# Causal layer: ten first-pass units of the second sequence among the first sequence's last two groups

## The chip, the cores and the metric

One Trainium2 chip, one core. The metric is the device time of one execution in microseconds, median of the runs shown.

## What is computed

Four layers follow each other. Each normalises `x` of shape (sequences, positions, 128), computes a branch `s` and a gate `g`, and sets `x = x + s * g`. Layer 0 is a selective scan with a mixture of eight experts; layer 1 is causal attention; layer 2 attention with rotary embeddings ("rope"); layer 3 attention with a distance bias. All have four sequences of 512 positions and 16 heads of 8. Only layer 1 and the start of layer 2 matter for the change:

```python
xn = _layernorm(x, axis=-1)
q, k, v = jnp.split(target @ w_qkv, 3, axis=-1)           # layer 1
scores = jnp.einsum("bhqd,bhkd->bhqk", q, k) * (1.0 / np.sqrt(HD))
scores = scores * causal - (1.0 - causal) * NEG
out = jnp.einsum("bhqk,bhkd->bhqd", softmax(scores), v)
x_ = out @ w_proj + b_proj + resid                        # then a layer norm: s
h = silu(xf @ w1[e]) * (xf @ w3[e])                       # experts, two of four a token
g = silu(sum_e cw[:, e] * (h @ w2[e]))
x = x + s * g
```

## The kernel before, in words

The kernel is written for each engine by hand. One list, `flow()`, gives the order of all steps; a step is `(what, layer, sequence, number)`. Every engine walks through the same list and takes the part of each step that is its own, so the list is the order on PE, on DVE, on ACT and in SyncE's DMA queue. Engines wait for each other by semaphores, each engine works strictly in the list's order. The list is made by small functions: `weave` puts lists among each other evenly, `placed` puts single steps at given fractions, `later` puts an item after the first two.

The steps of the causal layer, for one sequence:

- `q`: a head matmul (queries, keys; `queries_keys`, L1209), copied by ACT (L1675), split by DVE into three bf16 parts (`parts`, L2094 to L2097) and written to DRAM by SyncE (`part_out`, L2415). `ld` loads one group's stacks back (`causal_stack`, `quad_in`, L2419). A group is four heads; there are four groups.
- `a`, the first pass, 20 units (five a group): score matmuls of two or four heads into one of two PSUM slots (`scores_a`, mask L1250, scores L1267), and DVE's maximum over them (`maxima`, L2132, or L2124 for the unit of four heads). `mx` turns the maxima (L1275), DVE splits them (L2140, L2141), SyncE takes them to the stacks.
- `b`, the second pass, 20 units: score matmuls with the maxima taken off (`scores_b`, L1302 and L1322), into the same two slots in turn; ACT's `exp` (L1699) reads them. `pv` multiplies by the values (L1346), `bc` makes the denominators (L1355) and DVE scales the heads (L2150, L2152).
- `t` 0 to 3, the tail: turn (L1360), projection (L1366) with DVE's moments (L1812, L1816) and GpSimd's root, norm, combination with the gate (L2173 to L1942), and the next layer's normed and turned input (L1825, L1829, L1026).
- `f` and `dn`, 22 of each: one expert chunk, two matmuls (L1039, L1042), tanh on ACT (L1587), two DVE products (`gated` L1896, `hidden` L1902), and the down matmul (L1061) with DVE's weighted sum (L1924) at an expert's end.
- `gate`, `cw`: the routing.

The rope layer has the same, with other scores: `b` units 0 to 7 of a group are sums (L1312), which ACT reads in two `exp` with a sum (L1688); units 8 to 15 (L1316) are as above. Its head has four `q`, whose splits are longer (L2086 to L2088).

The first sequence's causal layer runs alone (`causal_alone`): first all `a` units woven with chunks 0 to 6, then the four groups of the second pass woven with chunks 9 to 21 and the second sequence's head. `causal_beside_rope(1)` then runs the second sequence's first pass beside the first sequence's tail and the rope layer's head, and its second pass beside the rope layer of the first sequence. The slot of each `a` or `b` unit is given in turn over the whole list (`slots`), whatever reads it:

```python
if what in ("a", "b"):
    last_slot = (last_slot + 1) % (3 if spare_banks else 2)
```

and SyncE's load of a group waits for the last second-pass unit of that group in the sequence before:

```python
sp.wait_ge(q[l, "b_ready"], NUB[l] * (b - 1) + quad_end(l, g))
```

Of the kernel before, what the change touches and what calls it, by code (L numbers as in the profile page):

```python
# [37 lines left out]
QUADS = NH // 4  # L38
# [312 lines left out]
def head_items(l, b):  # L351

    return [(what, l, b, n) for what, n in HEAD[l]]
# [136 lines left out]
def weave(*lists):  # L490

    at_ = [((2 * n + 1) / (2 * len(items)), k, n) for k, items in enumerate(lists) for n in range(len(items))]
    return [lists[k][n] for _, k, n in sorted(at_)]


def causal_group(b, g):

    u = [("b", 1, b, 5 * g + n) for n in range(5)]
    pv = [("pv", 1, b, 3 * g + n) for n in range(3)]
    return u[0:4] + pv[0:1] + u[4:5] + pv[1:3], ("bc", 1, b, g)  # L500


def rope_sums(b, g):

    return [("b", 2, b, 16 * g + n) for n in range(8)]


def rope_group(b, g):

    u = [("b", 2, b, 16 * g + 8 + n) for n in range(8)]  # L510
    pv = [("pv", 2, b, 4 * g + n) for n in range(4)]
    return u[0:4] + pv[0:1] + u[4:6] + pv[1:2] + u[6:8] + pv[2:4], ("bc", 2, b, g)


def later(items, item, n=2):

    return items[:n] + (item if type(item) is list else [item]) + items[n:]


def chunks(b, lo, hi):  # L520

    out = []
    for n in range(lo, hi):
        out += [("f", 1, b, n)] + [("dn", 1, b, n - 1)] * (n > 0)
    return out


def causal_alone():

    a = [("a", 1, 0, n) for n in range(20)]  # L530
    units = weave(a, chunks(0, 0, 7))
    early = [item for item in units if item[0] == "f"][:2]
    units = [item for item in units if item not in early]
    out = early + [("nm", 0, NB - 1, 0)] + units[:4] + [("tr", 0, NB - 1, 0)] + units[4:] + [("mx", 1, 0, 0)] + chunks(0, 7, 9)
    main, bc = [], None
    for g in range(QUADS):
        group, next_bc = causal_group(0, g)
        main += later(group, bc) if bc else group
        bc = next_bc
    head = head_items(1, 1)  # L540
    return out + weave(main, chunks(0, 9, 22), head[:4]) + [("dn", 1, 0, 21), bc] + [("ld", 1, 1, g) for g in range(3)]


def placed(main, *extras):

    out = []
    for n, item in enumerate(main):
        out.append(item)
        out += [e for at_, e in extras if e and n < at_ * len(main) <= n + 1]
    return out  # L550


def causal_beside_rope(b):

    c, p = b - 1, b - 2
    a = [("a", 1, b, n) for n in range(20)]
    tail1 = [("t", 1, b - 1, k) for k in range(4)]
    tail2 = [("t", 2, p, k) for k in range(4)] if p >= 0 else [None] * 4
    d = [("d2", 2, p, e) for e in range(4, E2)] if p >= 0 else [None] * 4
    head1, head2 = head_items(1, b + 1) if b + 1 < NB else [None] * 5, head_items(2, c)  # L560
    group, bc = rope_group(p, 3) if p >= 0 else ([], None)
    sums = rope_sums(p, 3) if p >= 0 else []
    out = [("ld", 1, b, 3), d[0]]
    out += placed(weave(a[0:4], chunks(b, 0, 1), sums[0:3]), (0.1, tail1[0]), (0.5, tail1[1])) + [d[1]]
    out += placed(weave(a[4:8], chunks(b, 1, 3), sums[3:8]), (0.3, tail1[2]), (1, tail1[3]))
    out += placed(weave(group, a[8:12]), *[(0.2 + 0.19 * n, item) for n, item in enumerate(head2[0:5])])
    out += [("ld", 2, c, 0), ("ld", 2, c, 1)] + later(weave(chunks(b, 3, 6), a[12:14]), bc, 1) + [("f", 1, b, 6), ("dn", 1, b, 5)]
    out += [d[2]] + later(a[14:16], ("v", 1, b, 0), 1) + [d[3]]
    out += weave(rope_sums(c, 0), chunks(b, 7, 9), a[16:20] + [("mx", 1, b, 0)])
    group, bc = rope_group(c, 0)  # L570
    out += placed(weave(chunks(b, 9, 10), group[:4]), (0.1, tail2[0]), (0.7, tail2[1])) + weave(group[4:], chunks(b, 10, 11))
    group, last = causal_group(b, 0)
    out += placed(later(weave(group, chunks(b, 11, 14), rope_sums(c, 1)), bc), (0.2, tail2[2]), (0.5, head2[5]), (0.9, head2[6]))
    group, bc = rope_group(c, 1)
    out += [("ld", 2, c, 2)] + placed(later(weave(group, chunks(b, 14, 16)), last), (0.1, tail2[3]), (0.3, ("mb0", 2, c, 0)),
                                      (0.5, ("mb1", 2, c, 0)), (0.75, ("u2", 2, c, 0)), (0.75, ("u2", 2, c, 1)))
    group, last = causal_group(b, 1)
    sums = rope_sums(c, 2)
    d = [("d2", 2, c, e) for e in range(4)]
    out += later(weave(group, sums[0:4], chunks(b, 16, 18)), bc) + d[0:1]  # L580
    group, bc = causal_group(b, 2)
    out += placed(later(weave(group[:4], sums[4:8]), last), (0.3, d[1]), (0.7, d[2]), (1, d[3]))
    out += placed(weave(group[4:], chunks(b, 18, 20)), (0.5, head1[0])) + [("ld", 2, c, 3)]
    group, last = rope_group(c, 2)
    out += placed(later(weave(group, chunks(b, 20, 22)), bc), (0.4, head1[1]), (0.75, ("u2", 2, c, 2)), (0.75, ("u2", 2, c, 3)))
    group, bc = causal_group(b, 3)
    out += placed(later(group, last), (0.5, ("dn", 1, b, 21))) + head1[2:4] + [bc]
    if b + 1 < NB:
        out += [("ld", 1, b + 1, g) for g in range(3)]
    return [item for item in out if item]  # L590
# [30 lines left out]
def flow():  # L621

    middle, tail = rope_alone()
    out = first_layer(head_items(1, 0)) + causal_alone()
    for b in range(1, NB):
        out += causal_beside_rope(b)
    return out + middle + last_layer(tail)
# [1922 lines left out]
```

## Time and profile before

| | us |
|---|---|
| median of 3 runs | 1806.19 (1805.27 to 1806.52) |
| profiled execution, its time | 1809.45 |
| profiled execution, its span | 1807.7 |
| PE busy in the span | 1508.9 (83%) |
| DVE busy | 1154.7 (64%) |
| ACT busy | 1075.8 (60%) |
| GpSimd busy | 191.9 (11%) |
| mean granted TensorE clock | 0.888 of full |
| DMA of a stack or of a part, issue to landing (median) | 2.4 |

Shares over the whole span are means over stages with different limits. The causal layer's stages lie between some 470 and 680 us, and are read one by one: a stretch in which one engine is busy all of the time has that engine as its limit, and one in which none is has its limit in waits. The granted clock of TensorE is a share of full speed, 1.00 being 2.4 GHz and 0.50 being 1.2 GHz; a mean between them is a mix of both.

### The profile page before, as it was taken

What the parts mean: (1) busy time and instruction counts of PE and PEld (TensorE: products, weight loads), DVE (VectorE), ACT (ScalarE), POOL (GpSimd) and SP (SyncE); (2) the same over time, 40 slices, a digit from 0 to 9 for tenths busy, and PEclk for the clock granted to TensorE, in tenths of its full rate; (3) what the DMA queues carried; (4) which work ended last, traced back from release to release, by engine and by line L of the source; (5) the groups of instructions that cost most, each with busy time, mean ns of one, the idle gap of its engine ahead of it and who ended that gap; (6) DMA issues with size and microseconds to landing.
All of it is one profiled execution on the core that took longest, in us unless ns stands there. A gap on an engine that the chain in (4) does not pass through costs nothing. (4 is left out here: it accounts for less than half of the span.)

```text
span 1807.7 us, 24122 instructions
## 1 busy us (share of the span) xinstructions
PE 1508.9 (83%) x8656; PEld 768.1 (42%) x8656; DVE 1154.7 (64%) x2283; ACT 1075.8 (60%) x1800; POOL 191.9 (11%) x151
## 2 busy tenths in 40 slices
PE   6999999998789679986889968888677778887887
PEld 3556556564445344442444424443233233322442
DVE  4989999999764863346653466432644758675623
ACT  5798787986024136654366543675376445777686
POOL 1333242332000000000000000000000000000103
PEclk9999999999699889897998978899666769898999
DMA  5423232353301030031200302000243151120102
GB/s 180 125 80 79 75 89 75 83 155 92 111 20 54 23 84 18 3 86 47 60 18 1 88 24 82 20 18 1 74 107 75 35 178 52 44 81 21 36 3 77
DMA packets 93912, 116.32 MB, mean 64 GB/s; under 512 B 10145, under 2 KB 74145, under 8 KB 93409
## 3 DMA queue, kind: packets, MB, share of 16 engines
q1 hardware_dynamic: 92432, 111.36, 21.9%
q0 software_dynamic: 1360, 3.41, 0.7%
q8 instruction: 70, 1.15, 0.3%
q14 instruction: 50, 0.40, 0.1%
HBM read 83.27 MB, written 31.46 MB: 63 GB/s over the span
## 5 line engine op out<-in xcount | busy, mean ns | idle before, releaser
L1699 ACT ACTIVATE scratch<-ps 128x1024 f32<-128x1024 f32 x288 | 286.8, 1021 | 184.1 <-PE ps L1322 72.0
L2132 DVE TENSOR_REDUCE neg_max<-ps 128x2 f32<-128x1024 f32 (+2 forms) x224 | 232.8, 1068 | 94.9 <-PE ps L1267 94.0
L1688 ACT ACTIVATE ps<-ps 128x512 f32<-128x512 f32 x256 | 150.1, 586 | 93.7 <-PE ps L1312 93.3
L1346 PE MATMUL ps<-scratch,values 128*32 128x512 f32 (+3 forms) x1344 | 175.1, 608 | 14.8 <-ACT scratch L1699 9.3
L1988 DVE TENSOR_TENSOR_SCAN scratch<-scratch 128x512 f32<-128x512 f32 x128 | 161.0, 1297 | 9.1 <-ACT scratch L1659 8.9
L1896 DVE SCALAR_TENSOR_TENSOR gated<-tanh,ps 128x512 f32<-128x512 f32 x88 | 60.4, 687 | 140.1 <-ACT tanh L1587 140.0
L1587 ACT ACTIVATE tanh<-ps 128x512 f32<-128x512 f32 x88 | 52.3, 595 | 159.2 <-PE ps L1039 159.0
L1074 PE MATMUL ps<-xnt,weights_even 128*128 128x512 f32 x256 | 127.2, 613 | 20.5 <-ACT hidden_shared L1570 9.5
L1039 PE MATMUL ps<-xnt,weights_odd 128*128 128x512 f32 x176 | 112.2, 724 | 0.0
L2313 POOL TENSOR_SCALAR variance_eps<-mean_var 128x4 f32<-128x4 f32 x20 | 5.3, 263 | 998.8 <-DVE mean_var L1816 998.8
L1042 PE MATMUL ps<-xnt,weights_odd 128*128 128x512 f32 x176 | 101.3, 660 | 10.4 <-DVE values L2114 10.4
L2145 DVE COPY head_out<-ps 128x512 f32<-128x512 f32 x48 | 33.0, 687 | 100.5 <-PE ps L1346 100.4
L1061 PE MATMUL ps<-weights_odd,hidden 128*128 128x128 f32 x640 | 95.0, 293 | 0.0
L1061 PEld LDWEIGHTS ps<-weights_odd,hidden 128*128 128x128 f32 x640 | 81.6, 198 | 29.8 <-issue 27.9
L1312 PE MATMUL ps<-scratch 48*128 48x512 bf16 x256 | 62.0, 456 | 35.5 <-ACT ps L1688 22.5
L1267 PE MATMUL ps<-scratch 52*128 52x256 bf16 (+7 forms) x704 | 89.7, 322 | 0.0
L1074 PEld LDWEIGHTS ps<-xnt,weights_even 128*128 128x128 f32 x256 | 48.1, 193 | 84.7 <-issue 53.1
L2350 POOL TENSOR_TENSOR weights_odd<-weights_odd,scratch 128x512 f32<-128x512 f32 x32 | 65.2, 2038 | 165.6 <-DVE scratch L1995 165.4
L1316 PE MATMUL ps<-scratch 48*128 48x512 bf16 x256 | 55.7, 437 | 30.4 <-DVE neg_max L2132 15.1
L1995 DVE TENSOR_TENSOR scratch<-scratch 128x512 f32<-128x512 f32 x128 | 80.8, 671 | 0.0
L2350 POOL TENSOR_TENSOR scratch<-scratch 128x512 f32<-128x512 f32 x32 | 61.0, 1907 | 132.7 <-DVE scratch L1995 132.6
L1111 PE MATMUL ps<-scratch,consts 128*128 128x512 f32 x128 | 67.5, 609 | 7.9 <-DVE scratch L1995 7.9
(328 smaller groups left out, 2852.8 us busy)
## 6 DMA issues: line engine op xcount, KB each, us to landing
scratch<-state_rows SPq DMA_DIRECT2D x64, 512.0 KB, 4.7
scratch<-parts_scratch SPq DMA_DIRECT2D x288, 96.0 KB, 2.4
parts_scratch<-weights_even SPq DMA_DIRECT2D x168, 128.0 KB, 2.4
weights_odd<-in_l SPq DMA_DIRECT2D x8, 519.5 KB, 6.7
weights_even<-in_l SPq DMA_DIRECT2D x1, 4096.0 KB, 16.2
weights_odd<-in_l SPq DMA_DIRECT2D x1, 4096.0 KB, 13.5
parts_scratch<-gated SPq DMA_DIRECT2D x15, 128.0 KB, 2.4
slots_scratch<-head_out SPq DMA_DIRECT2D x5, 256.0 KB, 5.1
```

Of the source, the lines that this page charges most:

```text
L1039: pe.matmul(ps[:, UP, :], W(l, "w1")[:, P * f:P * (f + 1)], tokens(b), start=True, stop=True)\
L1042: pe.matmul(ps[:, MI, :], W(l, "w3")[:, P * f:P * (f + 1)], tokens(b), start=True, stop=True)\
L1061: mm = pe.matmul(ps[:, YB, P * j:P * (j + 1)], buf[lo:lo + n, P * j:P * (j + 1)], W(l, "w2")[lo:lo + n, P * src:P * (src + 1)], start=(one ...
L1074: pe.matmul(ps[:, up_bank(0, n), :], W(0, "w1")[:, P * f:P * (f + 1)], tokens(n // NF[0]), start=True, stop=True).then_inc(q[0, "up_ready" ...
L1267: mm = pe.matmul(place(col + c0, c1 - c0), lhs, stack_of(l, b, 1 + turn)[p0:p0 + KA[l], s, c0:c1], start=False, stop=True, skip_group_chec ...
L1346: mm = pe.matmul(ps[32 * i:32 * i + 32, PV, q0:q0 + n], (vx[b % 2] if l == 3 else vx[l - 1])[:, c, VW * h:VW * h + 32], grain(l, b, s)[:, ...
L1688: ins = act.activation(bank, bank, ACT.Exp, accum_out=dens[:, j, h:h + 1])
L1699: act.activation(dst, src, ACT.Exp).then_inc(q[l, "exp_done"], 1)
L1988: dve.tensor_tensor_scan(hs[:, g, :], da[n % RING][:, g, :], ub[:, g, :], 0.0, ALU.mult, ALU.add)\
L1995: tt(hc[n % 3][:, g, :], hs[:, g, :], bc_rows[n % RING][:, 1, :], ALU.mult).then_inc(q[0, "hc_ready"], 1)
L2132: ins = dve.tensor_reduce(dst, ps[:, base:base + 2, col:col + n], AX.X, ALU.max, negate=True)
L2350: pool.tensor_tensor(y1[b % 2], y1[b % 2], hc[n % 3][:, 1, :], ALU.add)\
```

## The change

In `causal_alone`, the units a0 to a9 of the second sequence go among groups 2 and 3 (numbered from 0) of the first sequence's second pass. The `ld` steps of groups 0 to 2 stand at the head of groups 1 to 3, the head's steps (`q`, `q`, `gate`, `cw`) go among groups 0 and 1, and `bc` of a group comes after two steps of the next. In `causal_beside_rope`, for the second sequence alone, the tail's steps and the rope head's stand with a10 to a14 between them in an order written out by hand.

```diff
--- before.py
+++ after.py
@@ -532,13 +532,15 @@
     early = [item for item in units if item[0] == "f"][:2]
     units = [item for item in units if item not in early]
     out = early + [("nm", 0, NB - 1, 0)] + units[:4] + [("tr", 0, NB - 1, 0)] + units[4:] + [("mx", 1, 0, 0)] + chunks(0, 7, 9)
-    main, bc = [], None
-    for g in range(QUADS):
-        group, next_bc = causal_group(0, g)
-        main += later(group, bc) if bc else group
-        bc = next_bc
+    groups = [causal_group(0, g) for g in range(QUADS)]
     head = head_items(1, 1)
-    return out + weave(main, chunks(0, 9, 22), head[:4]) + [("dn", 1, 0, 21), bc] + [("ld", 1, 1, g) for g in range(3)]
+    f = chunks(0, 9, 22)
+    a = [("a", 1, 1, n) for n in range(10)]
+    out += weave(groups[0][0], f[0:6], head[0:2])
+    out += [("ld", 1, 1, 0)] + later(weave(groups[1][0], f[6:12], head[2:4]), groups[0][1])
+    out += [("ld", 1, 1, 1)] + later(weave(groups[2][0], f[12:18], a[0:4]), groups[1][1])
+    out += [("ld", 1, 1, 2)] + later(weave(groups[3][0], f[18:], a[4:10]), groups[2][1])
+    return out + [("dn", 1, 0, 21), groups[3][1]]
 
 
 def placed(main, *extras):
@@ -561,9 +563,15 @@
     group, bc = rope_group(p, 3) if p >= 0 else ([], None)
     sums = rope_sums(p, 3) if p >= 0 else []
     out = [("ld", 1, b, 3), d[0]]
-    out += placed(weave(a[0:4], chunks(b, 0, 1), sums[0:3]), (0.1, tail1[0]), (0.5, tail1[1])) + [d[1]]
-    out += placed(weave(a[4:8], chunks(b, 1, 3), sums[3:8]), (0.3, tail1[2]), (1, tail1[3]))
-    out += placed(weave(group, a[8:12]), *[(0.2 + 0.19 * n, item) for n, item in enumerate(head2[0:5])])
+    if b == 1:
+
+        out += tail1[0:1] + chunks(b, 0, 1) + tail1[1:2] + a[10:12] + chunks(b, 1, 2) + tail1[2:3] + a[12:13] + chunks(b, 2, 3) + tail1[3:4]
+        out += head2[0:2] + a[13:14] + head2[2:4] + a[14:15] + head2[4:5]
+        a = a[:12] + a[15:]
+    else:
+        out += placed(weave(a[0:4], chunks(b, 0, 1), sums[0:3]), (0.1, tail1[0]), (0.5, tail1[1])) + [d[1]]
+        out += placed(weave(a[4:8], chunks(b, 1, 3), sums[3:8]), (0.3, tail1[2]), (1, tail1[3]))
+        out += placed(weave(group, a[8:12]), *[(0.2 + 0.19 * n, item) for n, item in enumerate(head2[0:5])])
     out += [("ld", 2, c, 0), ("ld", 2, c, 1)] + later(weave(chunks(b, 3, 6), a[12:14]), bc, 1) + [("f", 1, b, 6), ("dn", 1, b, 5)]
     out += [d[2]] + later(a[14:16], ("v", 1, b, 0), 1) + [d[3]]
     out += weave(rope_sums(c, 0), chunks(b, 7, 9), a[16:20] + [("mx", 1, b, 0)])
```

PE, in group 2 of the first sequence's second pass, from the group's first unit. L1302/L1322 is a second-pass unit, L1039/L1042 a chunk, L1061 a down matmul, L1355 the denominators. Before:

```order
L1302 MATMUL ps<-consts 128x128 x2
L1322 MATMUL ps<-scratch 128x512 x2
L1061 MATMUL ps<-weights_odd,hidden 128x128 x4
L1302 MATMUL ps<-consts 128x128 x2
L1322 MATMUL ps<-scratch 128x512 x2
L1355 MATMUL ps<-consts,head_out 128x128 x4
L1039 MATMUL ps<-xnt,weights_odd 128x512
L1042 MATMUL ps<-xnt,weights_odd 128x512
L1302 MATMUL ps<-consts 128x128 x4
L1322 MATMUL ps<-scratch 128x384 x2
L1322 MATMUL ps<-scratch 128x128 x2
L1061 MATMUL ps<-weights_odd,hidden 128x128 x4
```

And now, where every line number after the changed functions is 8 higher (L1310/L1330, L1047/L1050, L1069, L1363), and L1258/L1275 is a first-pass unit of the second sequence:

```order
L1310 MATMUL ps<-consts 128x128 x2
L1330 MATMUL ps<-scratch 128x512 x2
L1047 MATMUL ps<-xnt,weights_odd 128x512
L1050 MATMUL ps<-xnt,weights_odd 128x512
L1363 MATMUL ps<-consts,head_out 128x128 x4
L1258 MATMUL ps<-consts 128x128 x2
L1275 MATMUL ps<-scratch 128x512 x2
L1310 MATMUL ps<-consts 128x128 x2
L1330 MATMUL ps<-scratch 128x512 x2
L1069 MATMUL ps<-weights_odd,hidden 128x128 x4
L1310 MATMUL ps<-consts 128x128 x4
L1330 MATMUL ps<-scratch 128x384 x2
```

The unit a0 now stands behind the chunk and the denominators, and the third unit of the row, b12 (the 128x384 one), takes the slot that DVE empties of a0.

DVE, between the first sequence's branch and the normed input of the rope layer (L1816/L1824 end the moments, L2132/L2140 and L2124/L2132 are maxima, L1896 and L1902 or L1904 and L1910 a chunk). Before:

```order
L1816 BN_AGGR mean_var<-stat 128x2 x4
L2132 TENSOR_REDUCE neg_max<-ps 128x2 x3
L2124 TENSOR_REDUCE neg_max<-ps 128x2x2
L1896 SCALAR_TENSOR_TENSOR gated<-tanh,ps 128x512
L1902 SCALAR_TENSOR_TENSOR hidden<-gated,ps 128x512
L2132 TENSOR_REDUCE neg_max<-ps 128x2
L2173 TENSOR_SCALAR branch<-branch,mean_var,rstd 128x128 x4
```

And now:

```order
L1824 BN_AGGR mean_var<-stat 128x2 x4
L2140 TENSOR_REDUCE neg_max<-ps 128x2 x3
L1904 SCALAR_TENSOR_TENSOR gated<-tanh,ps 128x512
L1910 SCALAR_TENSOR_TENSOR hidden<-gated,ps 128x512
L2181 TENSOR_SCALAR branch<-branch,mean_var,rstd 128x128 x4
```

Two of four first-pass units have gone from between the two steps of the tail.

PE, the turn of the second sequence's maxima (L1275, now L1283) beside the sums of the rope layer (L1312, now L1320). Before:

```order
L1312 MATMUL ps<-scratch 128x512 x2
L1039 MATMUL ps<-xnt,weights_odd 128x512
L1042 MATMUL ps<-xnt,weights_odd 128x512
L1312 MATMUL ps<-scratch 128x512 x2
L1250 MATMUL ps<-consts 128x128 x4
L1267 MATMUL ps<-scratch 128x256 x4
L1312 MATMUL ps<-scratch 128x512 x2
L1061 MATMUL ps<-weights_odd,hidden 128x128 x4
L1275 MATMUL ps<-consts,neg_max 16x128 x4
L1312 MATMUL ps<-scratch 128x512 x2
L1316 MATMUL ps<-scratch 128x512 x2
```

And now:

```order
L1320 MATMUL ps<-scratch 128x512 x4
L1047 MATMUL ps<-xnt,weights_odd 128x512
L1050 MATMUL ps<-xnt,weights_odd 128x512
L1320 MATMUL ps<-scratch 128x512 x2
L1283 MATMUL ps<-consts,neg_max 16x128 x4
L1320 MATMUL ps<-scratch 128x512 x2
L1069 MATMUL ps<-weights_odd,hidden 128x128 x4
L1320 MATMUL ps<-scratch 128x512 x2
L1324 MATMUL ps<-scratch 128x512 x2
```

The maxima of a19 now come much earlier than the turn, and the turn stands between the sums' units b5 and b6, one unit earlier than before.

## Rows read from the trace of the kernel before

**Rows 1.** Busy us by stretch: PE, PEld, DVE, ACT, POOL; clock; DMA share; GB/s.
```profile
552.00:590.19 38.19, 38.19 (x285) 21.98 (x285) 17.82 (x52) 15.32 (x19) 0.00 (x0) 1.00 0.22 63
590.19:640.42 50.23, 29.01 (x140) 14.64 (x138) 42.83 (x88) 6.49 (x11) 2.53 (x4) 0.80 0.17 47
640.42:655.84 15.42, 15.15 (x78) 9.42 (x79) 10.09 (x18) 1.79 (x3) 0.00 (x0) 0.89 0.56 154
655.84:675.09 19.25, 13.73 (x72) 6.18 (x73) 10.83 (x17) 11.31 (x34) 0.00 (x0) 0.91 0.00 1
```

**Rows 2.** Timeline, PE: starts of two score units and of what follows.
```profile
502.87 0.40 PE L1250 MATMUL ps<-consts 128*128 128x128 bf16 x4 [0.34 <-DVE neg_max L2132]
...
503.53 1.12 PE L1039 MATMUL ps<-xnt,weights_odd 128*128 128x512 f32 x2
...
558.15 0.28 PE L1302 MATMUL ps<-consts 128*128 128x128 bf16 x2
...
558.68 0.65 PE L1355 MATMUL ps<-consts,head_out 128*128 128x128 f32 x4
```

**Rows 3.** Groups of instructions, first pass of the first sequence (490 to 513 us), DVE.
```profile
L2132 DVE TENSOR_REDUCE neg_max<-ps 128x2 f32<-128x1024 f32 x6 | 7.3, 1218 | 0.0
```

**Rows 4.** Timeline, PE and DVE: chunk f10, then `down` and denominators.
```profile
526.89 1.12 PE L1039 MATMUL ps<-xnt,weights_odd 128*128 128x512 f32 x2
...
528.71 0.39 PE L1302 MATMUL ps<-consts 128*128 128x128 bf16 x4
...
529.40 0.69 DVE L1902 SCALAR_TENSOR_TENSOR hidden<-gated,ps 128x512 f32<-128x512 f32 x1
...
530.23 1.10 PE L1209 MATMUL ps<-xnt,weights_odd 128*128 128x512 f32 x2 [0.81 <-DVE hidden L1902]
...
557.16 1.16 PE L1061 MATMUL ps<-weights_odd,hidden 128*128 128x128 f32 x8
...
559.17 1.02 PE L1039 MATMUL ps<-xnt,weights_odd 128*128 128x512 f32 x2
```

**Rows 5.** Busy us in two stretches, columns as rows 1; timeline, PE, at 750 us.
```profile
664.00:672.00 8.00, 6.40 (x42) 3.30 (x41) 3.90 (x6) 6.07 (x18) 0.00 (x0) 1.00 0.00 0
...
748.00:764.00 16.00, 14.68 (x76) 7.89 (x78) 4.05 (x12) 8.40 (x18) 0.00 (x0) 0.68 0.00 0
...
750.21 0.42 PE L1312 MATMUL ps<-scratch 48*128 48x512 bf16 x2 [0.56 <-ACT ps L1688]
```

**Rows 6.** Timeline, DVE: the first sequence's tail and the rope layer's head.
```profile
598.31 0.38 DVE L1816 BATCH_NORM_AGGREGATE mean_var<-stat 128x2 f32<-128x6 f32 x4
...
605.98 1.11 DVE L2173 TENSOR_SCALAR branch<-branch,mean_var,rstd 128x128 f32<-128x128 f32 x4
...
611.88 0.38 DVE L1816 BATCH_NORM_AGGREGATE mean_var<-stat 128x2 f32<-128x6 f32 x4
...
615.80 1.11 DVE L1825 TENSOR_SCALAR xn<-x,mean_var,rstd 128x128 f32<-128x128 f32 x4
...
624.76 1.22 DVE L2124 TENSOR_REDUCE neg_max<-ps 128x4 f32<-128x1024 f32 x1
```

**Rows 7.** Timeline, PE: second sequence's last first-pass units beside rope units.
```profile
657.68 0.40 PE L1250 MATMUL ps<-consts 128*128 128x128 bf16 x4 [1.44 <-DVE neg_max L2132]
...
658.33 2.07 PE L1039 MATMUL ps<-xnt,weights_odd 128*128 128x512 f32 x2
...
661.90 0.39 PE L1312 MATMUL ps<-scratch 48*128 48x512 bf16 x2
...
675.09 0.39 PE L1316 MATMUL ps<-scratch 48*128 48x512 bf16 x2 [1.25 <-DVE xnt_sequence L2141]
```

**Rows 8.** The page's costliest groups: ACT, `exp` of one bank; tanh of a chunk.
```profile
L1688 ACT ACTIVATE ps<-ps 128x512 f32<-128x512 f32 x256 | 150.1, 586 | 93.7 <-PE ps L1312 93.3
...
L1587 ACT ACTIVATE tanh<-ps 128x512 f32<-128x512 f32 x88 | 52.3, 595 | 159.2 <-PE ps L1039 159.0
```

**Rows 9.** Timeline, SyncE's queue: the load of group 2's stacks.
```profile
567.73 1.72 SPq L2419 DMA_DIRECT2D scratch<-parts_scratch  x4
```

## The prediction

> **What bounds the kernel now.** First the busy times by stretch [rows 1]. They show five stages one after another with different limits. From 522.4 to 590.2 us, the first sequence's second pass, PE is the limit: from 552.00 to 590.19 it is busy for 38.19 of 38.19 us, DVE for 17.82. From 590.19 to 640.42, where the first sequence's tail runs beside the start of the second sequence's first pass, it is the other way round: PE 29.0 busy of 50.2 us, DVE 42.8. From 640.42 to 655.84 PE is full again (15.15 of 15.42). From 655.84 to 675.09 no engine is full: PE 13.73, DVE 10.83, ACT 11.31 of 19.25 us, so there the time lies in waits between them. Second, the timeline of each stage, for what a moved unit costs in it.
>
> **What the change does.** A unit of the first pass is a few matmuls into one of two PSUM slots and a maximum over them by DVE. All 20 units of the second sequence stand after 590 us now. Ten of them (a0 to a9) go among groups 2 and 3 of the first sequence's second pass. The question is what they cost where PE is full, and what they give back where DVE is.
>
> **Stage one, to 590 us: +8.6 us.** With four mask and four score matmuls a unit takes PE 0.66 us (502.87 to 503.53), with two of each 0.53 (a second-pass unit of that shape, 558.15 to 558.68) [rows 2]; two of the first kind, four of the second and four between (taken as 0.64) are 1.32 + 2.12 + 2.56 = 6.0 us. PE has no idle time there, so all of it lengthens the stage. DVE's part, ten times about 1.22 us [rows 3], is 12.3 us beside 20 us of idle DVE time in the stretch, so it fits in total. It doesn't fit everywhere, since first-pass and second-pass units now take the same two slots in turn, and a slot is free only when DVE has read it. DVE works in order, and a maximum that stands behind an expert chunk starts late: chunk f10 has its first matmul at 526.89, the next PE work at 528.71 (1.82 us), and its `hidden` ends at 529.40 + 0.69, 3.20 us after the start [rows 4]. Unit a0 stands right behind such a chunk and a head scaling: its maximum would start 3.8 us after the chunk's start (the 3.20 and some 0.56 for two small instructions) and end at 5.1, while PE reaches the next user of that slot (b12) at 1.82 + 0.49 (denominators) + 0.53 + 0.53 (two units) + 0.99 (`down`) = 4.36, each a difference of starts in [rows 2, 4]. That is a wait of 0.75. The same sum gives 0.55 for a4, before a5, and 0.55 for a7, before a8; the other seven have their slot in time. Together 1.9. Last, the second sequence's head matmuls move up. q1 now stands right behind f11 and needs the bank that f11's `hidden` frees, a wait of some 3.34 - 1.82 = 1.5; today q0 waits 0.81 behind f10 and one unit [rows 4], and no longer does (in its new place a unit and a `down` precede it). +0.7. Sum: 6.0 + 1.9 + 0.7 = 8.6. Bounds: 6.0 if no slot is ever late; 12.3 if each moved maximum delays PE for its whole length.
>
> Such short waits have a second possible price, the TensorE clock. From 664 to 672 us PE is busy 6.40 of 8 us in many short waits and the granted clock stays 1.00; but right after a wait of 0.56 us at 750.2 it falls, and its mean from 748 to 764 is 0.68 [rows 5], which is 16 x 0.32 = 5.1 us of clock lost. So rows show both. I take no fall: PE stays busier here than in either of those stretches, and this stage's 38 us show 1.00 [rows 1].
> The Trainium skill, "TensorE: Matmul & The Clock Gate", section "A second HAM failure mode: psum-queue depth-cycling", says that a kernel which cycles PSUM banks makes PE idle briefly between groups of matmuls, often enough that the clock swings between its two levels. By it this stage would cost 8.6 + 5.1 = 13.7 us and not 8.6; the row at 748 us agrees, the one at 664 doesn't.
>
> **Stage two, the tail, 590 to 640 us: -6.3 us.** DVE's queue here, in order:
> - The chunk f0 moves ahead of the projection t1 on PE, so its `hidden` is done sooner and the branch starts 0.5 earlier.
> - From the end of the first moments (598.31 + 0.38) to `branch` scaling at 605.98 are 7.3 us [rows 6]: three maxima, the wait for chunk f1 (PE ran it late, because the slots were late), f1's two instructions, one more maximum. Afterwards two maxima and f1: 1.22 + 1.28 + 1.4 = 3.9. -3.4.
> - From the second moments (611.88 + 0.38) to the normalisation at 615.80: two maxima and f2 today, 3.5 us; then one and f2, 2.6. -1.0, with rounding. GpSimd's square root (1.3 us) stays hidden behind them.
> - PE no longer has a8 between the transposes and q0: -0.2. Among the operand splits a9's maximum (624.76, 1.22) and a11's (two reductions, taken as 1.28) go, and a14's comes in ahead of the values: -1.2.
> Sum: 0.5 + 3.4 + 1.0 + 0.2 + 1.2 = 6.3. PE's low clock here (0.80 [rows 1]) is hidden behind DVE on both sides. SyncE issues the splits' 24 and the stacks' 16 DMAs as they come ready; they come earlier, so nothing waits. Bounds: -4.7 (only the nine maxima that go from this path, 10.9 us, less the five that come, 6.2) and -7.5 (a14's delay hidden too).
>
> **Stage three, 640 to 656 us: 0.** Four units stand there before and after, and PE does the same work. Bounds: 1 either way, for the phase of the clock.
>
> **Stage four, 655.84 to 675.09 us: -6.0 us.** a16, a17, a18 are gone: 1.8 us of PE. So is the wait of 1.44 on a late maximum, behind which f7 ran at half clock (658.33 to 661.90, 3.57 us where a chunk takes 1.82 at full) [rows 7]: 1.7. What is left are the eight sums' units (`b` 0 to 7) of the rope layer, which ACT reads in two instructions of 0.59 each [rows 8], two chunks, two `down`, one maximum and the turn of the maxima. Followed step by step from 655.84: b1 at 658.0, b2 at 659.7 (waits for ACT), b3 at 661.1, f8 at 661.7, b5 at 663.5, the turn at 664.0. DVE reads it after f8's `hidden`, 666.0 to 667.3; b6 waits for that, since it now stands right behind the turn and takes the same bank: 2.9 us (b8 does so today, later, and waits 1.25 [rows 7]). Then `down`, b7, and b8 at 669.1 against 675.09 today. So of the three units' cover a new wait is born, and 6.0 remain. Bounds: -1.8 (only their matmuls) and -8.0 (b6 not late; then ACT is the limit, 16 x 0.59 and two tanh of 0.60 in 10.6 us and what lies between them).
> From there PE is busy for most of the time and the order is as before, so what is won is kept.
>
> **Loads.** SyncE's program is the same row for row, whatever the words of the change say: its steps for stacks already waited for each group's last use. Group 2's load is issued at 567.73, when that group's last unit has just been computed, and not at the end of the stage [rows 9]. a0 and a5 come over 10 us after their groups are free, a load is issued within 1.7 us and lands 2.4 later. Cost 0; bound: 4 if one is late.
>
> **Sum.** 8.6 - 6.3 - 6.0 = -3.7 us. Bounds added up: 6.0 - 7.5 - 1 - 8.0 = -10.5, and 12.3 - 4.7 + 1 - 1.8 = +6.8. The profiled execution took 1809.45 us (span 1807.7), 3.26 above the runs' median of 1806.19; I take the difference over: 1802.5 us. A measurement of this kernel tells 0.2%, 3.6 us, from no change, so the forecast lies on that line.
>
> **Rivals.**
> 1. *Nearly nothing, about -1 us (1805).* Stage four gives only 3.3, since b6's new idle time of 2.9 us halves the clock for the rows behind it, or f7 stays slow. For: f7's half clock after 1.44 us. Against: from 664 to 672 today PE idles often at 1.00. Chance 0.23, one fall of the clock in stage one among it (-3.7 + 5.1 = +1.4).
> 2. *Slower: the clock falls twice.* Place: the slot waits before b12, a5 and a8, each short, in a stage where PE is the limit and every half-clock microsecond counts. Price: 5.1 each. One fall leaves +1.4; two give -3.7 + 10.2 = +6.5, 1812.7 us. It decides from a loss of 7.3 us of clock. For: 748 to 764. Against: no fall in the 38 us of rows 1. This is where the skill's rule above leads. 0.13.
> 3. *Better: no slot is late and b6 isn't either*, 6.0 - 6.3 - 8.0 = -8.3, 1797.9 us. For: the three stage-one waits are sums of small numbers. Against: the order puts a0, a4, a7 behind chunks. 0.15.
> 4. *The loads don't do as said*: a0 or a5 waits for its stack, +4: 1806.5. 0.03.
>
> **Numbers.** The forecast has 0.46, of which some 0.29 lies beyond -3.6. Faster by over 0.2%: 0.29 + 0.15 = 0.44. Within 0.2%: 0.17 + 0.19 + 0.03 = 0.39. Slower: 0.13 + 0.04 (rival 1 with more clock lost) = 0.17. Range: 1796.5, near the lower bound (1795.7), to 1810, short of two falls.
>
> **What would show it.** Of the changed kernel: between the first sequence's first `b` unit and its last denominators 75.9 us where 67.3 stand now (522.37 to 589.70), less or more by the slot waits; PE idle there some 3 us for DVE `neg_max` and `hidden`; the clock 1.00. From the last denominators to chunk f3's second matmul 44.4 us (now 50.7, to 640.42). From b0 to b8 of the rope layer 13.3 us (now 19.25) with a wait for `xnt_sequence` near 3 us. I am wrong if the clock shows under 0.95 in the first of these, or if the third keeps 17 us or more.

## The result

| | before | changed |
|---|---|---|
| median of the runs (20 each) | 1805.98 | 1802.24 |
| lowest and highest | 1802.23, 1811.25 | 1798.67, 1806.17 |
| profiled execution's span | 1807.7 | 1799.5 |
| mean granted clock | 0.888 | 0.891 |

The ratio is 0.9978, with a 95% interval of 0.9971 to 0.9985: 3.74 us less than before. Two later measurements of the same two kernels gave 0.9995 (0.998 to 1.001) and 0.9993 (0.9984 to 1.0003). The later two lie outside the first interval, and both of their own intervals reach 1, so the medians put the gain anywhere between nothing and 4 us.

A sharper scale is a stretch inside the profile. It begins at the first second-pass unit of the causal layer (522.37 us before, "b0" from here) and ends at the 21st set of denominators on PE, here before and after:

```profile
1148.45 0.66 PE L1355 MATMUL ps<-consts,head_out 128*128 128x128 f32 x4
```

```profile
1140.42 0.66 PE L1363 MATMUL ps<-consts,head_out 128*128 128x128 f32 x4
```

It takes 1148.45 - 522.37 = 626.08 us before and 1140.42 - 517.86 = 622.56 after: -3.5. Ahead of it layer 0 took 517.6 to 523.5 us in the profiles of this study, behind it, up to PE's last group of matmuls, lie 650.2 to 651.3 us in all of them but one (654.5 in the second profile of the kernel before), and no edit touches either part. The stretch itself repeats: 626.24 in a second profile of the kernel before, 622.66 and 622.68 in two more of the changed one.

### The profile page after: what moved, and what is told of

It is laid out like the page before. It is cut to its first block and busy times, and to the rows that moved or that the text cites. A ratio compares the mean times of both kernels' runs of the same rounds, so it can differ in the third digit from the quotient of the medians.

```text
span 1799.5 us, 24123 instructions
## 1 busy us (share of the span) xinstructions
PE 1503.6 (84%) x8656; PEld 767.3 (43%) x8656; DVE 1152.6 (64%) x2283; ACT 1074.2 (60%) x1800; POOL 193.4 (11%) x151
## 3 DMA queue, kind: packets, MB, share of 16 engines
q0 software_dynamic: 1360, 3.41, 0.7%
## 5 line engine op out<-in xcount | busy, mean ns | idle before, releaser
L2140 DVE TENSOR_REDUCE neg_max<-ps 128x2 f32<-128x1024 f32 (+2 forms) x224 | 232.6, 1067 | 96.8 <-PE ps L1275 95.9
L1904 DVE SCALAR_TENSOR_TENSOR gated<-tanh,ps 128x512 f32<-128x512 f32 x88 | 60.4, 686 | 145.4 <-ACT tanh L1595 145.3
L1047 PE MATMUL ps<-xnt,weights_odd 128*128 128x512 f32 x176 | 109.8, 709 | 1.2 <-DVE gated L1904 1.2
L1050 PE MATMUL ps<-xnt,weights_odd 128*128 128x512 f32 x176 | 98.5, 643 | 13.4 <-DVE values L2122 13.4
L1069 PE MATMUL ps<-weights_odd,hidden 128*128 128x128 f32 x640 | 96.3, 297 | 0.0
L1069 PEld LDWEIGHTS ps<-weights_odd,hidden 128*128 128x128 f32 x640 | 83.1, 201 | 30.3 <-issue 27.4
L1320 PE MATMUL ps<-scratch 48*128 48x512 bf16 x256 | 61.8, 455 | 36.5 <-ACT ps L1696 20.8
L1275 PE MATMUL ps<-scratch 52*128 52x256 bf16 (+7 forms) x704 | 89.4, 321 | 0.0
```

The source lines that it names most:

```text
L1047: pe.matmul(ps[:, UP, :], W(l, "w1")[:, P * f:P * (f + 1)], tokens(b), start=True, stop=True)\
L1050: pe.matmul(ps[:, MI, :], W(l, "w3")[:, P * f:P * (f + 1)], tokens(b), start=True, stop=True)\
L1069: mm = pe.matmul(ps[:, YB, P * j:P * (j + 1)], buf[lo:lo + n, P * j:P * (j + 1)], W(l, "w2")[lo:lo + n, P * src:P * (src + 1)], start=(one ...
L1275: mm = pe.matmul(place(col + c0, c1 - c0), lhs, stack_of(l, b, 1 + turn)[p0:p0 + KA[l], s, c0:c1], start=False, stop=True, skip_group_chec ...
L2140: ins = dve.tensor_reduce(dst, ps[:, base:base + 2, col:col + n], AX.X, ALU.max, negate=True)
```

## Profile after, stage by stage

Busy times by stretch, with the columns of [rows 1]; the first stretch here is the whole of stage one, from b0:

```profile
517.86:593.37 75.51, 73.24 (x526) 39.51 (x523) 43.23 (x90) 29.19 (x36) 0.00 (x0) 1.00 0.15 43
593.86:639.06 45.20, 25.78 (x97) 12.35 (x95) 34.59 (x78) 6.49 (x11) 2.53 (x4) 0.77 0.21 57
639.06:654.48 15.42, 15.15 (x78) 9.42 (x79) 10.09 (x18) 1.79 (x3) 0.00 (x0) 0.89 0.51 143
654.48:668.41 13.93, 10.37 (x52) 5.11 (x54) 6.99 (x13) 9.81 (x30) 0.00 (x0) 0.96 0.01 2
```

The groups of PE instructions in stage one that had idle time before them:

```profile
L1310 PE MATMUL ps<-consts 128*128 128x128 bf16 x64 | 6.9, 221 | 0.4 <-DVE neg_max L2140 0.4
L1258 PE MATMUL ps<-consts 128*128 128x128 bf16 x32 | 3.4, 220 | 0.6 <-DVE neg_max L2132 0.4 <-DVE neg_max L2140 0.2
L1217 PE MATMUL ps<-xnt,weights_odd 128*128 128x512 f32 x4 | 2.2, 637 | 1.3 <-DVE hidden L1910 1.3
```

All of them have DVE as releaser and none a DMA, so no stack came late. They are the waits that the prediction named: b12 behind a0, a5 and a8 behind a4 and a7, and q1 behind chunk f11. In the timeline of PE:

```profile
531.66 1.12 PE L1217 MATMUL ps<-xnt,weights_odd 128*128 128x512 f32 x2 [1.27 <-DVE hidden L1910]
...
557.32 0.40 PE L1310 MATMUL ps<-consts 128*128 128x128 bf16 x4 [0.40 <-DVE neg_max L2140]
...
574.85 0.27 PE L1258 MATMUL ps<-consts 128*128 128x128 bf16 x2 [0.37 <-DVE neg_max L2132]
...
585.62 0.40 PE L1258 MATMUL ps<-consts 128*128 128x128 bf16 x4 [0.23 <-DVE neg_max L2140]
```

Stage two begins on PE with the first sequence's last denominators. Chunk f0 (L1047, L1050) now stands behind the turn of the heads:

```profile
593.37 0.66 PE L1363 MATMUL ps<-consts,head_out 128*128 128x128 f32 x4
595.15 0.70 PE L1368 MATMUL ps<-consts,heads_out 128*128 128x128 f32 x4 [1.12 <-DVE heads_out L2160]
595.64 1.92 PE L1047 MATMUL ps<-xnt,weights_odd 128*128 128x512 f32 x2
597.35 1.87 PE L1050 MATMUL ps<-xnt,weights_odd 128*128 128x512 f32 x2
599.05 1.05 PE L1374 MATMUL ps<-weights_odd,head_out 128*128 128x128 f32 x8
```

From f0's start to the projection are 3.41 us, where chunk f10 at full clock took 1.82 [rows 4]: f0 ran at half clock. The DVE rows that answer to [rows 6]:

```profile
602.73 0.38 DVE L1824 BATCH_NORM_AGGREGATE mean_var<-stat 128x2 f32<-128x6 f32 x4
...
606.65 1.11 DVE L2181 TENSOR_SCALAR branch<-branch,mean_var,rstd 128x128 f32<-128x128 f32 x4
...
612.55 0.38 DVE L1824 BATCH_NORM_AGGREGATE mean_var<-stat 128x2 f32<-128x6 f32 x4
...
615.27 1.10 DVE L1833 TENSOR_SCALAR xn<-x,mean_var,rstd 128x128 f32<-128x128 f32 x4
```

And PE in stage four, which answers to [rows 7], from the turn of the maxima (L1283) on:

```profile
663.00 0.60 PE L1283 MATMUL ps<-consts,neg_max 128*16 128x128 f32 x4
666.29 0.39 PE L1320 MATMUL ps<-scratch 48*128 48x512 bf16 x2 [2.68 <-DVE xnt_sequence L2149]
666.61 1.47 PE L1069 MATMUL ps<-weights_odd,hidden 128*128 128x128 f32 x8
668.01 0.60 PE L1320 MATMUL ps<-scratch 48*128 48x512 bf16 x2
668.41 0.63 PE L1324 MATMUL ps<-scratch 48*128 48x512 bf16 x2
668.97 1.98 PE L1047 MATMUL ps<-xnt,weights_odd 128*128 128x512 f32 x2
670.79 1.02 PE L1050 MATMUL ps<-xnt,weights_odd 128*128 128x512 f32 x2
```

The new wait is there, 2.68 us, and behind it a score pair of 0.39 takes 0.60 and the first half of a chunk 1.82 (668.97 to 670.79) instead of 0.96: half clock for some 3 us.

The stages in numbers, from one landmark on PE to the next: b0, the first sequence's last denominators, the second matmul of chunk f3, the rope layer's first sums' unit, and the rope layer's unit 8, "b8" from here. The last two columns are the rest to the 21st denominators and the whole:

| kernel, profile | stage one | two | three | four | b8 to 21st | sum |
|---|---|---|---|---|---|---|
| before | 67.33 | 50.72 | 15.42 | 19.25 | 473.36 | 626.08 |
| before, second | 67.34 | 50.79 | 15.43 | 19.29 | 473.39 | 626.24 |
| changed | 75.51 | 45.69 | 15.42 | 13.93 | 472.01 | 622.56 |
| changed, second | 75.53 | 44.19 | 16.68 | 13.67 | 472.59 | 622.66 |
| changed, third | 75.53 | 44.19 | 16.68 | 13.67 | 472.61 | 622.68 |

From b8 on the instructions of PE and of DVE and their order are the same in every kernel of this study, so what differs in the fifth column is not work.

## Experiments

All are the changed kernel with one edit, unless said otherwise. Ratios are against the kernel before on the same chip.

**The two kernels unchanged**, for second profiles.

> The kernel before once more, for a second profile. Theory (the change's own stages give about -1.1 us up to the rope layer's first denominators, and the rest of a profile's difference is where TensorE's clock happens to fall later on): from the first second-pass unit to the first sequence's last denominators 67.3 us, from there to chunk f3's second matmul 50.7, then 15.4, then 32.4 to the first denominators of the rope layer, each within 0.3; the stretch after it, to 1027 us, differs from the first profile by 0.5 to 2.5 us. Rival (the later 2.5 us are the change's own doing): that stretch repeats within 0.3 us.

> The changed kernel once more. Theory: stage one 75.5 us, stage two 45.7, stage three 15.4, stage four to the rope layer's first denominators 28.2, each within 0.5, and the stretch after it differs from the first profile of the change by 0.5 to 2.5 us. Rival: it repeats within 0.3 us. Time: 0.9978 of the kernel before.

Measured: one run of the kernel before, 1814.17 us; 12 of the changed one, 1806.23, ratio 0.9995 (0.998 to 1.001). The landmarks are in the table. Stage two is 1.5 shorter than in the first profile of the changed kernel, since f0 ran at full clock there, and stage three is 1.26 longer, at a clock of 0.82 for 0.89. The sum stays at 622.7. So the same kernel has its slow pieces now in one stage, now in the next. The expectations had stages two and three of the changed kernel as in the first profile (45.7 and 15.4) and its time at 0.9978; all three missed. For the kernel before, 32.4 us were expected from the rope layer's first unit to its first denominators, and it took 34.13: behind the same wait of 1.25 us chunk f9 ran at full clock in the first profile and at half clock in the second, 1.7 us longer. In this order:

```profile
675.42 1.12 PE L1039 MATMUL ps<-xnt,weights_odd 128*128 128x512 f32 x2
```

```profile
676.37 0.39 PE L1316 MATMUL ps<-scratch 48*128 48x512 bf16 x2 [1.25 <-DVE xnt_sequence L2141]
676.69 2.08 PE L1039 MATMUL ps<-xnt,weights_odd 128*128 128x512 f32 x2
```

**The slot waits taken away.** The maxima of a0 to a9 read 8 columns only, which leaves out most of these ten maxima:

```diff
-ps[:, base:base + 2, col:col + n]
+ps[:, base:base + 2, col:col + min(n, few)]     # few = 8 for u < 10 of sequence 1, else 512
```

> The changed kernel whose ten moved units reduce over 8 columns of each head and not over all (so the second sequence's maxima aren't the true ones); matmuls, order and waits stay. Theory (stage one's growth of 8.2 us is PE's own 6 us for ten units, 1 us in waits for late slots, the rest head and order): the three slot waits (0.40, 0.37, 0.23) vanish, stage one goes from 75.5 to 74.4 us, no more. Rival (VectorE's 12 us are what costs): stage one falls by over 2.5 us.

Measured: 1802.62 us, ratio 0.998 (0.9969 to 0.999). Stage one is 74.01, 1.5 less, and in its groups of PE instructions only one wait is left:

```profile
L1310 PE MATMUL ps<-consts 128*128 128x128 bf16 x64 | 6.9, 220 | 0.0
...
L1258 PE MATMUL ps<-consts 128*128 128x128 bf16 x32 | 3.4, 220 | 0.0
...
L1217 PE MATMUL ps<-xnt,weights_odd 128*128 128x512 f32 x4 | 2.2, 637 | 1.3 <-DVE hidden L1910 1.3
```

The three slot waits were late maxima, then: 1.0 of the 1.5 us is theirs. The other 0.5 is busy time of PE (72.74 us for 73.24), which nothing here assigns, and by it the stage is 0.4 below the 74.4 expected. The rival, over 2.5 us, is refuted. From b0 to b8 it takes 147.69 against 150.07 in the second profile of the changed kernel, and yet the sum to the 21st denominators is 623.66, 1.0 more: behind b8 it takes 475.97 for 472.59.

**The second head matmul later**, behind `down` 10 in group 1 and no longer behind f11:

```diff
-out += weave(groups[0][0], f[0:6], head[0:2])
+out += weave(groups[0][0], f[0:6], head[0:1])
+out.insert(out.index(("dn", 1, 0, 10)) + 1, head[1])
```

> The changed kernel with the second sequence's second head matmul behind the down matmul that follows chunk f11, not right behind the chunk. Theory: PE's wait of 1.27 us for f11's hidden shrinks to 0.3 or less and stage one goes from 75.5 to 74.5 us; the kernel is 1 us faster. Rival (the wait only moves): stage one stays within 0.3.

Measured: 1803.66 us, ratio 0.9977 (0.9965 to 0.9989); stage one 76.07, 0.5 more. q1's wait is gone, but q0's is back and the denominators of group 0 wait for a copy that now stands behind more DVE work:

```profile
L1364 PE MATMUL ps<-consts,head_out 128*128 128x128 f32 x16 | 2.5, 280 | 0.7 <-DVE head_out L2154 0.7
...
L1218 PE MATMUL ps<-xnt,weights_odd 128*128 128x512 f32 x4 | 2.2, 637 | 0.8 <-DVE hidden L1911 0.8
```

The wait has moved and nothing is won: of the two expectations the rival is the nearer one.

**The last denominators ahead of the last `down`**, to start the tail earlier:

```diff
-return out + [("dn", 1, 0, 21), groups[3][1]]
+return out + [groups[3][1], ("dn", 1, 0, 21)]
```

> The changed kernel with the last denominators of the first sequence ahead of its last down matmul. Theory (PE's wait of 1.12 us for the scaled heads, and the half clock in which chunk f0 then runs, delay the projection and with it the whole tail): the wait goes below 0.3 us, f0 takes 1.8 us and not 3.4, the tail stage up to chunk f3's second matmul is 2 to 3 us shorter, the kernel 2 to 3 us faster than the changed one. Rival (the tail is limited by VectorE's work, f0's place doesn't matter): the tail is under 0.6 us shorter.

> The early denominators a second time. First: 619.42 us in the stretch, of which only 0.3 lay before the rope layer's first denominators. Theory (the edit is worth 0.3, the other 2.9 were where the clock fell): 621 to 622.7 now, time as the changed kernel's. Rival (it is worth 3): 619.4 within 0.5.

Measured: 1803.28 us, 0.9974 (0.9958 to 0.999), and the second time 1803.17 us, 0.9985 (0.9974 to 0.9996). The heads' wait is gone from the tail, but the denominators wait themselves:

```profile
597.91 0.66 PE L1363 MATMUL ps<-consts,head_out 128*128 128x128 f32 x4 [0.80 <-DVE head_out L2153]
598.40 1.06 PE L1069 MATMUL ps<-weights_odd,hidden 128*128 128x128 f32 x8
599.39 1.16 PE L1069 MATMUL ps<-weights_odd,hidden_shared 64*128 64x128 f32 x8
600.47 0.66 PE L1368 MATMUL ps<-consts,heads_out 128*128 128x128 f32 x4
600.97 1.02 PE L1047 MATMUL ps<-xnt,weights_odd 128*128 128x512 f32 x2
```

From b0 to b8 are 149.46 and 149.48 us, 0.6 less than in the changed kernel's second profile; the sums are 619.42 and 619.39, 3.2 less. Most of the difference arises where nothing was edited: 469.96 us behind b8 for 472.59. f0 runs at full clock, as expected, but the 2 to 3 us expected of the tail did not come. The second time the sum was expected back at 621 to 622.7, and it repeated at 619.4, as its rival had it. So those 2.6 us come with this edit each time, though they don't lie where it acts, and no run shows by what chain.

**The turn of the maxima earlier**, ahead of chunk f8 and not behind it. DVE then reads it ahead of f8's products:

```diff
+    if b == 1:
+        out.remove(("mx", 1, b, 0))
+        out.insert(out.index(("b", 2, c, 4)), ("mx", 1, b, 0))
```

> The changed kernel with the turn of the second sequence's maxima one unit and one chunk earlier (ahead of rope unit b4). Theory (b6's wait of 2.68 us is VectorE reading the turned maxima only after chunk f8, and the half clock behind it costs another 1 us): the wait for the turned maxima falls below 1.5 us, the clock stays at 1.00, and the stage from b0 to the rope layer's first denominators is 2 to 3 us shorter, the kernel as much faster. Rival (ScalarE's exp are the limit there, 16 of 0.59 us): under 0.8 us shorter, other waits of PE for ScalarE take the place of this one.

> The early turn a second time. First: 619.36 us in that stretch, 3.2 less than the changed kernel, of which 1.8 lie in its own stage. Theory (1.8 are the edit's, the rest is where the clock falls later): its own stages repeat (b8 - b0 of the rope layer 13.4, then 13.2), the whole stretch comes between 619 and 621.5. Rival (all of it is the edit's): 619.4 within 0.3 again, and the time is 0.2% under the changed kernel's.

Measured: 1802.3 us, 0.9971 (0.9957 to 0.9985), and the second time 1801.7 us, 0.9973 (0.9961 to 0.9985). PE in the second profile; the lines are 3 higher than in the changed kernel:

```profile
661.86 0.60 PE L1286 MATMUL ps<-consts,neg_max 128*16 128x128 f32 x4
664.04 0.39 PE L1323 MATMUL ps<-scratch 48*128 48x512 bf16 x2 [1.58 <-DVE xnt_sequence L2152]
664.36 1.12 PE L1050 MATMUL ps<-xnt,weights_odd 128*128 128x512 f32 x2
665.33 1.02 PE L1053 MATMUL ps<-xnt,weights_odd 128*128 128x512 f32 x2
...
669.35 0.39 PE L1327 MATMUL ps<-scratch 48*128 48x512 bf16 x2 [0.81 <-ACT ps L1699]
```

The wait falls from 2.68 to 1.58 and no row behind it is at half clock. Stage four takes 13.36 in both profiles, only 0.3 to 0.6 less, since waits for ACT come in its place (0.81 before b8). The piece from b8 to the rope layer's first denominators takes 13.17 in both, for 14.26 to 14.56 in the changed kernel's three. Together that is 1.7 us less, whichever profiles are compared; the 2 to 3 us expected were too many. The 13.17 are not the edit's alone: the kernel before shows 13.17 and 14.84 for the same piece. The sums are 619.36 and 619.24, 3.3 less than the changed kernel's; the half of that which lies further on has no cause shown, and the second measurement fits both of its expectations.

**Three edits together** (the second head later, the denominators first, the turn early).

> Three edits on the changed kernel at once: the last denominators ahead of the last down matmul, the turn of the maxima before rope unit b4, the second head matmul behind the down matmul. Theory (their gains lie in different stages and add, 3.2 + 3.2 by the profiles, of which part is the clock's phase, and 1): 4 to 7 us faster than the changed kernel, 0.994 to 0.996 of the kernel before. Rival (most of the two gains was one and the same chance of where the clock falls later): 2 us faster than the changed kernel at most, 0.997 of the kernel before.

Measured: 1802.79 us, 0.9978 (0.9968 to 0.9988), sum 622.31. b0 to b8 takes 149.80. Stage four and the piece behind it repeat the early turn's 13.36 and 13.17. The gains of the single edits further on don't add up: together they are gone (472.51 us from b8 on). The rival, at most 2 us under the changed kernel, is the expectation that fits.

**Fifteen units moved and not ten**:

```diff
-a = [("a", 1, 1, n) for n in range(10)]
+a = [("a", 1, 1, n) for n in range(15)]
```

with a0 to a5 in group 2, a6 to a14 in group 3 and none of them left in the tail.

> Fifteen units moved and not ten: a10 to a14 too go among groups 2 and 3 and leave the tail and the rope layer's head. Theory (a unit costs PE's 0.6 us plus short slot waits in stage one, and gives VectorE's 1.2 us in the tail): stage one 79 to 80 us (75.5 with ten), the stretch from the last denominators to f3's second matmul 44.2 to 40 us, so the kernel between 1.5 us faster and 0.5 slower than with ten. Rival (with six or nine units a group VectorE's queue makes nearly every slot late): stage one over 81.5 us and the kernel over 1 us slower.

Measured: 1804.82 us, 0.9986 (0.9976 to 0.9997). In the two stretches to chunk f3's second matmul:

```profile
520.52:600.07 79.55, 76.55 (x558) 41.01 (x555) 49.16 (x97) 29.21 (x36) 0.00 (x0) 1.00 0.14 41
600.07:640.37 40.30, 22.55 (x68) 10.84 (x67) 29.19 (x72) 6.49 (x11) 2.53 (x4) 0.70 0.21 59
```

Stage one costs 4.0 more (3.3 of PE's work and 0.7 of slot waits), the tail gives back 3.9 against the changed kernel's second profile. So PE's price and DVE's gain are even for these five units, as the expectation allowed. Stage three took only 13.86 us, its clock at 1.00 (16.68 at 0.82 in the changed kernel), but from b8 on it is 475.08 for 472.59; the sum, 623.29, is no better.

**The new order without the units.** The head's steps and the denominators stand as in the change, but no first-pass unit is moved, and `causal_beside_rope` has its old order:

```diff
-a = [("a", 1, 1, n) for n in range(10)]
+a = []
-    if b == 1:
+    if False:
```

> The change without its ten units: the second sequence's head, the loads' steps and the denominators stand as in the changed kernel, the 20 units all after the first sequence's end in the order of the kernel before. Theory (what costs in stage one is the ten units' own matmuls, 6.7 us, and their slot waits, 1.0; the new order costs 0.5): stage one 67.3 + 0.5 = 67.8 us, the later stages as before the change (27.8, 23.0, 15.4, 19.3 us each within 1.3), the whole stretch 626.5 and the time equal to the kernel before. Rival (the new order itself saves part of the 3.5 us): the stretch under 625 us.

Measured: 1814.04 us, ratio 1.0039 (1.0025 to 1.0054): slower, where I had expected no difference. The expectation missed. The stages are 68.28, 51.72, 16.53 and 19.25, and the rest behind b8 is 477.99; the sum is 633.77, 7.7 above before. Only the first +0.95 lies where the order differs (q1's wait of 1.3 for q0's 0.8, and 0.5 of PE's time). From there on the order on PE and DVE is that of the kernel before, row for row. What PE shows there is clock. In stage two PE's rows are at half clock sooner; the unit at 600 us starts behind the same wait of 3.27 in both, and in this kernel its four mask matmuls take 0.61 and not 0.40:

```profile
600.61 0.61 PE L1258 MATMUL ps<-consts 128*128 128x128 bf16 x4 [3.27 <-DVE neg_max L2140]
601.15 0.61 PE L1275 MATMUL ps<-scratch 48*128 48x256 bf16 x4
601.69 2.08 PE L1047 MATMUL ps<-xnt,weights_odd 128*128 128x512 f32 x2
603.55 1.92 PE L1050 MATMUL ps<-xnt,weights_odd 128*128 128x512 f32 x2
```

And further on, the same 100 matmuls in the kernel before, then in this one:

```profile
867.26:886.64 19.38, 18.06 (x100) 11.36 (x97) 14.42 (x31) 3.68 (x8) 0.00 (x0) 0.91 0.30 83
```

```profile
871.47:895.55 24.08, 22.76 (x100) 13.31 (x99) 15.02 (x30) 3.68 (x8) 0.00 (x0) 0.71 0.21 60
```

4.7 us in one place, with the granted clock at 0.71 and not 0.91. Which edit of the order sets this off, and by what chain, wasn't separated.

**The changed kernel once more**, measured together with this one.

> The changed kernel a third time. So far its b0-to-1027-us stretch (from the first second-pass unit to the rope layer's second group of heads of the third sequence) took 622.56 and 622.66 us against 626.08 and 626.24 of the kernel before, while its parts moved by up to 1.5 us from one profile to the next. Theory (the change is worth 3.5 us; where the clock falls moves time between stages and mostly comes back): again 622.6 within 0.5; time 0.997 to 0.999 of the kernel before. Rival (the agreement of two was chance): outside 621.5 to 623.7.

Measured: 1806.36 us, 0.9993 (0.9984 to 1.0003); its profile repeats the second one within 0.02 us in each of the five columns. The time was expected at 0.997 to 0.999 and missed that. On the same chip the kernel with the units (1806.36) is 7.7 us faster than the new order without them (1814.04). That is no price of the units: of the 7.7 us that the order alone adds to the stretch, 0.95 lie where the order differs, and nothing shows whether the others come with that order once the units are in it.

## Why the prediction was right or wrong

The forecast of 1802.5 us stands 0.3 from the first median, 1802.24. The later two (1806.23, 1806.36, where the kernel before had 1806.76 and 1805.83) are inside the range as well, but they belong rather to rival 1, nearly nothing. Its steps, one by one:

- **Stage one, forecast +8.6, measured +8.2.** PE's busy time grew from 66.52 to 73.24 us, by 6.7 and not 6.0. Of this 0.5 is the new order's, which the prediction put at nothing (67.01 with the order alone), and 6.2 the ten units'. The slot waits were 1.0 (0.40, 0.37, 0.23) and not 1.9: right in place, twice too large, since each was a difference of summed starts. The head's waits were +0.46 and not +0.7. The small maxima confirmed the mechanism.
- **The clock in stage one, forecast 1.00, measured 1.00** in every profile of every kernel, with PE cycling through two slots behind waits of 0.2 to 1.3 us. A fall of the clock was priced at 5.1 us. The Trainium skill ("TensorE: Matmul & The Clock Gate", "A second HAM failure mode: psum-queue depth-cycling") tells of a kernel whose clock swings while it cycles PSUM banks; this trace doesn't agree with that in this stage. Rival 2, two falls of the clock in this stage, is refuted in its place.
- **Stage two, forecast -6.3, measured -5.0 in one profile and -6.6 in two.** The step that failed in the first is f0 ahead of the projection: counted as -0.5, it was +0.75 (from the last denominators to the first moments 9.36 us for 8.61), since f0 ran at half clock behind the 1.12 wait. The DVE queue between the moments and the branch gave 3.75 (forecast 3.4), the second moments 1.2 (1.0), the rest 0.8 (1.4).
- **Stage three, forecast 0 within 1, measured 0 and +1.26.** The clock again: the upper bound was 0.3 too low.
- **Stage four, forecast -6.0, measured -5.3 and -5.6.** The new wait was 2.68 (forecast 2.9). What the prediction left out is the half clock behind this wait: with the turn one chunk earlier it is gone, with 0.3 to 0.6 before b8 and 1.1 to 1.4 after it. This is the mechanism of rival 1, at some half of its price. Against the kernel before the price is open, since its own piece behind b8 took 13.17 or 14.84.
- **"What is won is kept", the step that failed.** To b8 the sum is -2.2 (first profiles) and -2.8 (second), not -3.7. The whole reads -3.5 and -3.6 because another 1.4 and 0.8 us came in behind b8, where the order is the same as before. The whole agrees with the forecast only by this addition. In the same stretch the kernel with the order alone takes 4.6 us more than the kernel before, and the one with the small maxima 2.6 more.
- **The loads** cost nothing; rival 4 is refuted. **Rival 3** needed stage one at 6.0 and b6 in time, and neither is so.

So the mechanisms named for the edited stages were there, their sum was 0.9 to 1.5 us too good, and the time outside them, taken as fixed, moves by as much as the change. That the first measurement lies on the forecast doesn't prove the sum.

The best version is the changed kernel with the turn earlier: 0.9971 and 0.9973 against before, 4.5 and 4.1 us. Measured together with the changed kernel it is 3.9 and 4.7 us faster (1802.3 for 1806.23, 1801.7 for 1806.36). Over the changed kernel's first measurement it shows no gain.

## What to carry to other kernels

Where work moves from a stage that waits for one engine to a stage that another engine fills, add up the price on both engines unit by unit: here the change with ten units gained 2.2 to 2.8 us up to b8, and the next five came out even in the two stages they touch. Put the instruction that others wait for ahead of a chunk of work on the reading engine, not behind it: here it cut a wait from 2.68 to 1.58 us, and in three profiles no slow rows stood behind it, where all three of the changed kernel had them. The length alone doesn't decide it, as a wait of 1.25 us in the kernel before had slow rows behind it in one profile of two. And where a predicted gain is 0.2%, compare landmarks in two profiles of each kernel, since the stages after the edit can move by more than the edit itself.

## What the runs showed of the hardware

- The granted clock makes unchanged code take a different time. From b8 to the 21st denominators PE has the same instructions in the same order in all kernels, and the stretch took 469.2 to 478.0 us. For one kernel it repeats (473.36 and 473.39; 469.96 and 469.91; 472.59 and 472.61, with 472.01 once), so it isn't noise of single profiles. It is clock and not waiting: from the rope layer's first denominators on, the kernel with the order alone takes 463.18 us and the early turn 456.42, and PE's busy time differs by even more (385.59 and 377.30). That small differences in when work arrives decide it is a reading that no run isolates.
- The same rows behind the same wait run at either level. Chunk f0 behind 1.12 us of waiting took 3.41 us (1.2 GHz) in one profile of the changed kernel and 1.73 (2.4 GHz) in the next, here the third:

```profile
600.14 0.66 PE L1368 MATMUL ps<-consts,heads_out 128*128 128x128 f32 x4 [1.12 <-DVE heads_out L2160]
600.63 1.02 PE L1047 MATMUL ps<-xnt,weights_odd 128*128 128x512 f32 x2
601.50 1.02 PE L1050 MATMUL ps<-xnt,weights_odd 128*128 128x512 f32 x2
602.36 1.05 PE L1374 MATMUL ps<-weights_odd,head_out 128*128 128x128 f32 x8
```

  The profiles differ in when b0 came: 517.86 us in the one, 522.84 in the other, after an unedited layer 0. The kernel with the turn early shows the same pair (b0 at 519.34 with a slow f0, at 522.27 with a fast one).
- The Trainium skill ("TensorE: Matmul & The Clock Gate", "What's actually happening") says that the number of slow matmuls varies from run to run with the phase of the gate at the kernel's start. The two pairs of profiles agree with that; no run here moved the start alone, so the cause is argued and not shown.
